# Row stores by all 16 channels, and a partition with every second row of a half block, in a 2048 x 2048 equivariant convolution

**Trace summary.** The page is one execution under the profiler, slowest core; times in us unless marked ns, Lnnn a source line. Parts: engine busy times, 40 slices in busy tenths (PEclk is TensorE's granted clock), DMA queues, the critical chain, the costliest instruction groups (busy, mean ns, idle before and its releaser), DMA issues. The chain is left out here.

```text
span 3115.8 us, 31519 instructions
## 1 busy us (share of the span) xinstructions
PE 2015.6 (65%) x5594; PEld 691.5 (22%) x5594; DVE 2399.9 (77%) x2102; ACT 1294.0 (42%) x2840; POOL 1699.0 (55%) x2756
## 2 busy tenths in 40 slices
PE   6667666766666656766666666667666765666664
PEld 0000000022222222222222222222222222222222
DVE  7777777768988888888789889888988993454442
ACT  4666666643333333333333333333333333333333
POOL 0000000006767776777677778777677785566566
PEclk7666666668888888888788888888888887887887
DMA  9999999979989999999999999999999999888886
GB/s 404 421 422 421 421 422 421 421 181 247 256 227 256 258 241 255 239 254 248 237 245 254 265 235 259 256 261 267 246 246 247 271 276 224 185 182 181 199 168 97
DMA packets 571707, 842.79 MB, mean 270 GB/s; under 512 B 178190, under 2 KB 473102, under 8 KB 538766
## 3 DMA queue, kind: packets, MB, share of 16 engines
q1 hardware_dynamic: 195856, 421.88, 38.7%
q0 software_dynamic: 220160, 270.38, 35.7%
q10 hardware_dynamic: 155518, 148.97, 20.0%
HBM read 570.75 MB, written 268.44 MB: 269 GB/s over the span
## 5 line engine op out<-in xcount | busy, mean ns | idle before, releaser
L326 POOL DMA_DIRECT2D out<-result x2304 | 1435.2, 623 | 1272.3 <-ACT result L447 851.4
L527 PE MATMUL psum<-mixed_in,mix 128*128 128x512 f32 x2304 | 1323.0, 728 | 831.8 <-ACT result L447 634.5
L447 ACT ACTIVATE result<-psum,per_row_now 128x256 f32<-128x256 f32 x2304 | 869.3, 488 | 1336.3 <-issue 891.5
L619 DVE STREAM_TRANSPOSE mixed_in<-turned 64x2048 f32<-64x2048 f32 x288 | 1057.5, 3672 | 30.3 <-PE psum L533 23.2
L718 DVE STREAM_TRANSPOSE turned<-result 64x2048 f32<-64x2048 f32 x224 | 824.0, 3679 | 215.0 <-ACT result L447 115.8
L527 PEld LDWEIGHTS psum<-mixed_in,mix 128*128 128x128 f32 x2304 | 519.2, 235 | 1526.5 <-issue 1352.8
L474 PE MATMUL psum<-turned,result 128*32 128x512 f32 x2048 | 426.0, 921 | 216.2 <-DMA turned<-in_x 216.2
L574 DVE BATCH_NORM_STATS2 result<-turned 128x6 f32<-128x512 f32 x640 | 394.7, 679 | 0.0
L330 POOL DMA_DIRECT2D out<-turned x448 | 263.7, 589 | 137.0 <-issue 119.8
L533 PE MATMUL psum<-along_now,spread 96*128 96x512 bf16 x1152 | 297.0, 379 | 8.5 <-ACT along_now L418 8.5
L385 ACT ACTIVATE mixed_in<-turned 128x2048 bf16<-128x2048 f32 x96 | 183.4, 1910 | 230.5 <-DMA turned<-in_x 230.4
(11 more groups left out here) (94 smaller groups left out, 112.3 us busy)
## 6 DMA issues: line engine op xcount, KB each, us to landing
turned<-in_x SPq DMA_DIRECT2D x256, 1024.0 KB, 14.3
turned<-in_x SPq DMA_DIRECT2D x576, 256.0 KB, 11.6
out<-result POOLq DMA_DIRECT2D x2304, 64.0 KB, 6.4
mixed_in<-in_x ACTq DMA_DIRECT2D x568, 256.0 KB, 9.4
out<-turned POOLq DMA_DIRECT2D x448, 256.0 KB, 7.9
mixed_in<-in_x SPq DMA_DIRECT2D x8, 256.0 KB, 10.1
result<-in_weights ACTq DMA_DIRECT2D x31, 1.0 KB, 5.8
result<-in_consts SPq DMA_DIRECT2D x1, 290.5 KB, 5.2
```

The lines of the kernel that those rows point to most:

```text
L326: pool.dma_start(rows, slot.rearrange("p (m s) -> p m s", s=B)).then_inc(direct_stored[kk % 2], 16)
L447: one = nc.scalar.activation(result[:, lo:lo + B], banks[:, m, :], ACT.Identity, bias=per_row_now[:, par, k * M_UNIT + m:k * M_UNIT + m + 1])
L527: nc.tensor.matmul(banks[j], mix[:, :], mixed_flat[:, lo:lo + BANK], start=True, stop=False, skip_group_check=True)
L619: v.transpose(unit_side(mixed_flat, UPPER, k), unit_strips(UPPER, par, k)).then_inc(turned_ready, 1)
```

**Starting point.**

| what | value |
|---|---|
| time, median of 3 (lowest to highest) | 3090.88 us (3064.34 to 3113.62) |
| time of the profiled execution | 3117.47 us |
| its span in the profile | 3115.8 us |
| TensorE's granted clock, mean | 0.796 of full speed |
| VectorE busy | 2399.9 us (77%) |
| TensorE matmul busy | 2015.6 us (65%) |
| GpSimd busy | 1699.0 us (55%) |
| ScalarE busy | 1294.0 us (42%) |
| moved by DMA | 842.79 MB, 270 GB/s over the span |

**Reference program.**

```python
def reference(x, L0_conv_weights, L0_conv_bias):
    # _gn: 8 groups of 2 channels, mean and variance over (2, 2048, 2048)
    # PARTITIONS: the 15 set partitions of {input i, input j, output i, output j}
    # each gives one einsum of the input (or its diagonal, row, column or total mean)
    # with a 16 x 16 weight matrix, spread to out[o, i, j]
    x = x + _L0_conv_ref(_gn(x), L0_conv_weights, L0_conv_bias)
    return x
```

**Modification.** Before, one of the 4 partitions of a channel held 64 adjacent rows of the block (a quarter), and a turn took one row of each quarter. Now the block is cut in two halves of 128 rows; two of a channel's four partitions belong to a half, one with its even rows and one with its odd rows. A turn's four rows are then two adjacent ones of either half. In the transposes the four values that belong together lay 64 apart in `turned`; now they are two runs of two adjacent values, 128 apart. Successive turns are two rows apart instead of one. A row of a block is 1 KB in memory as before, and successive rows of one load or store are now 16 KB apart instead of 8 KB.

The row stores of a piece were 16 DMAs, one for each channel, with 4 partitions x 16 rows (64 KB); now they are 4 DMAs, one for each of the four partitions of a channel, with 16 channels x 16 rows (256 KB), of the same shape as the row loads. The tables of vectors and the addition on the diagonal follow the new order of rows.

```diff
@@
 Q = 4
+PAIR = 2
+APART = Q // PAIR
...
-PIECE_STORES = C * 16
+PIECE_STORES = Q * 16
@@
         def direct_dram(t, at_block, kk, rr):
             r, s = at_block
-            return t[:, bass.ds(r * B + (rr * M_BLOCK + kk * 2 * M_UNIT), 2 * M_UNIT), bass.ds(s * B, B)]
+            h, w = rr // PAIR, rr % PAIR
+            rows = t.rearrange("c (n w) s -> c n w s", w=PAIR)
+            return rows[:, bass.ds(r * (B // PAIR) + (h * M_BLOCK + kk * 2 * M_UNIT), 2 * M_UNIT), w, bass.ds(s * B, B)]
@@
         def unit_strips(base, par, k):
 
             v = turned[base:base + H, par, :].rearrange("p (b c r) -> p b c r", b=SB, c=C8)
-            return v.rearrange("p b c (q m) -> p m b c q", q=Q)[:, k * M_UNIT:(k + 1) * M_UNIT]
+            return v.rearrange("p b c (h m w) -> p m b (c h) w", h=APART, w=PAIR)[:, k * M_UNIT:(k + 1) * M_UNIT]
@@
             def store_piece(at_block, kk):
-                r, s = at_block
-                for c in range(C):
-                    rows = out[c, bass.ds(r * B, B), bass.ds(s * B, B)].rearrange("(q m) s -> q m s", q=Q)[:, kk * 2 * M_UNIT:(kk + 1) * 2 * M_UNIT, :]
-                    slot = result[UPPER + c * Q:UPPER + (c + 1) * Q, (kk % 2) * PIECE:(kk % 2 + 1) * PIECE]
-                    pool.dma_start(rows, slot.rearrange("p (m s) -> p m s", s=B)).then_inc(direct_stored[kk % 2], 16)
+                for rr in range(Q):
+                    pool.dma_start(direct_dram(out, at_block, kk, rr), piece_side(result, UPPER, kk, rr)).then_inc(direct_stored[kk % 2], 16)
@@
-            vec_m = vec.rearrange("p (r q m) -> p q r m", q=Q, m=M_BLOCK)
+            vec_m = vec.rearrange("p (r h m w) -> p h w r m", h=APART, m=M_BLOCK, w=PAIR)
...
-                nc.tensor.matmul(psum[:, 4, :], row_mix[:, rr, :], vec_m[:, rr, :], start=(rr == 0), stop=(rr == Q - 1))
+                nc.tensor.matmul(psum[:, 4, :], row_mix[:, rr, :], vec_m[:, rr // PAIR, rr % PAIR], start=(rr == 0), stop=(rr == Q - 1))
...
@@
-                lo = unit_cols(k) + k * M_UNIT
-                step = B + 1
+                lo = unit_cols(k) + k * M_UNIT * PAIR
+                step = B + PAIR
...
-                    "p m (q w) -> p m q w", q=Q)[:, :, :, 0]
-                v.tensor_tensor(here, here, diag_add[UPPER:P, :, :], ALU.add).then_inc(taken, 1)
+                    "p m (h n) -> p m h n", h=APART)[:, :, :, 0:PAIR]
+                v.tensor_tensor(here, here, diag_add[UPPER:P, :, :].rearrange("p m (h w) -> p m h w", w=PAIR), ALU.add).then_inc(taken, 1)
```

More of the change, by code:

```diff
@@ L508, in _ @@
             for rr in range(Q):
-                nc.tensor.matmul(psum[:, 4, :], row_mix[:, rr, :], vec_m[:, rr, :], start=(rr == 0), stop=(rr == Q - 1))
+                nc.tensor.matmul(psum[:, 4, :], row_mix[:, rr, :], vec_m[:, rr // PAIR, rr % PAIR], start=(rr == 0), stop=(rr == Q - 1))
             for rr in range(Q):
-                nc.tensor.matmul(psum[UPPER:P, 5, :], diag_mix[:, rr, :], vec_m[:, rr, :], start=(rr == 0), stop=(rr == Q - 1))
+                nc.tensor.matmul(psum[UPPER:P, 5, :], diag_mix[:, rr, :], vec_m[:, rr // PAIR, rr % PAIR], start=(rr == 0), stop=(rr == Q - 1))
             pe.wait_ge(means_ready, 1)
```

**Effect.** Slower: a run takes 2.9% more time than it did.

The kernel after takes 3178.29 us (median, 3174.39 to 3184.44), against 3078.5 us before in the same set of runs: a ratio of 1.0292, 95% interval 1.0245 to 1.034. It is slower by 2.9%; 2740 us were forecast. The profiled execution of the kernel before took 3117.47 us, 1.3% above that median, so the spans of the two profiles are 64 us apart and the medians 100 us.

A forecast was written before the change was run, and what follows sets the result against it. The prediction took the DMA engines as the bound: cheaper row stores would save 270 us in 28 pair blocks and 80 us in 8 diagonal blocks, 3091 - 350 = 2740 us, range 2570 to 2970.

The forecast's parts named there:

- That DMA decides: Pair stage: DMA engines, busy 97% at 255 GB/s, set the time, though VectorE is busy 743 of 840 us.
- The transpose: VectorE's transposes: 3.68 us falls to 2.7 us each, 43 us a block instead of 59; skill estimate 2.2 us.
- The price of a row store: Row stores: about 5.8 us per MB, derived on the diagonal; if 256 KB stores bring 3.5, each block sheds about 10 us.
- the forecast's second case: If a row store's DMA cost stays, DMA's 97% leaves only some 50 to 100 us to gain, about 3010 us.
- The sum by stage: 28 pair blocks go from 66 to 56 us each, saving 270 us; 8 diagonal blocks save 80 us; 2740 us in all.
- The named way to slower: Row stores over all channels cost 18% more per MB; 36 blocks take 4.4 us more each, 3250 us; slower: 0.06.

**Why the prediction was wrong.**

**The main cause.** The kernel became slower because its row stores in flight write closer together in memory. Each piece is stored by four DMAs that run at the same time: GpSimd issues them within 2.4 us, and one lands 9.2 us after its issue (median). Before, the rows of a piece lay in four quarters of the block; now two of the four stores write alternate rows of the same 32, and the other two those of another 32. With the rest of the change kept and the old order put back in loads and stores alike, the kernel took 3087.09 us, 0.9948 of before; with the new order in the stores alone it took 3209.42 us, 1.0356 of before, and with the new order in the loads alone 3068.24 us, 0.988. In the pair blocks the stores' queue went from 3.84 to 4.46 us for a MB with the new order in the stores alone (its share of the time of the 16 DMA engines, times the length of the stretch, over the MB that it moved), and on the diagonal, where it holds row stores alone, from 4.95 to 5.97. The step of 16 KB between the rows of one store is not the cause: with that step kept but the rows in between stored two pieces later, the time was 0.9881 of before. Four stores into 64 adjacent rows, without the step, took 1.2577 of before.

Two things stay open. These runs had the stores of a piece 512 KB apart, two by two interleaved at 8 KB, or 128 KB apart, so closeness is not told apart from a cost of particular distances, and what it is in the memory that they share, no run here shows. And in the kernel after, where the loads have the new order as well, the queues' times do not show the loss as such: the stores' queue took 3.92 us for a MB, the row loads 4.69 (4.42 with both in the old order), and the DMA engines were busy for 92% instead of 95% of the pair blocks. That the stores cause it rests on the runs in which one side was changed.

**That DMA decides: right, as far as the runs show.** The forecast took the DMA engines, busy for 97% at 255 GB/s in the pair blocks, as the bound, and not VectorE. With fast transposes as the only change, VectorE's busy time fell to 464 of 840 us, the DMA stayed at 96% and 255 GB/s, and the kernel took 1.0006 of before. VectorE's 743 busy of 840 us were not a second bound.

**The transpose: right in direction, and cheaper than the bound taken.** Forecast was 2.7 us by the rate of another VectorE pass; measured were 2.30 us instead of 3.68, 1.13 ns for an element. The Trainium skill's "Vector Engine (DVE) Microarchitecture Reference" (The SBUF access granule: adjacent pairs) states the full rate, 1.05 ns for an element, for runs of two adjacent words, an estimate of 2.2 us. The trace nearly agrees: its 2.30 us are some 0.15 us above that rate. VectorE then stood idle behind ScalarE for 882 us before the transposes back, and the kernel gained little: beside stores over all channels, fast transposes took the kernel from 1.0026 to 0.9948 of before in the old row order, and from 1.0478 to 1.0292 in the new one.

**The price of a row store: the step that failed.** The forecast derived 5.8 us of all engines per MB for the row stores of 64 KB, and let 256 KB bring that to 3.5, which was to free 350 us. No row showed a row store at 3.5; it was an "if" that went into the sum. On the diagonal, once the strip stores are done, the price can be read directly: before, the software queue had 36.8% of 450 us for 28.73 MB, 5.76 us per MB. With the larger stores alone it was 5.04, with fast transposes beside them 4.95, and in the kernel after, with the new row order, 5.20 (36.3% of 390 us for 27.25 MB). So the size was worth 0.7 to 0.8 us per MB, a third of the 2.3 that were taken. That 5.8 came out is partly luck: the stretch from 2500 us that it was derived from still held 60 us of pair blocks, which end at about 2560 us and not at 2490, and the loads, taken at 3.8, took 4.23 (rows) and 3.92 (strips) on the diagonal.

In the pair blocks, three quarters of the sum, the larger stores freed nothing. With them alone the packets of the stores' queue fell from 160,013 to 62,080 in 1680 us and its time from 3.85 to 3.79 us per MB, while the loads beside it became dearer: 4.38 instead of 4.15 us per MB for the row loads, 3.76 instead of 3.44 for the strip loads. Even the forecast's second case, some 3010 us if the price stayed, asked too much: without the new row order, the larger stores and the fast transposes together took 0.9948 of before.

**The sum by stage.** Forecast were 270 us less for the 28 pair blocks and 80 us less for the 8 diagonal blocks. Measured in the profiles: 124 us more and 53 us less. Larger stores and fast transposes in the old row order account for 61 us more and 65 us less; the new row order then added 63 and 13 (one profile each). The 61 us go with the stores: with these alone the pair blocks took 59 us longer, with fast transposes alone 5 us less. With the larger stores ScalarE's wait for stores fell from 286 to 35 us in a window of 1680 us, and TensorE's wait for row loads grew from 150 to 371. That the larger stores come at once and so delay the loads fits this, but was not tested by itself. The diagonal's gain fits the cheaper stores and the shorter issues (a block's row stores took GpSimd 40 us to issue before and 9 after), which no run separates.

**The named way to slower: it named the stores, with another cause.** It was that row stores over all channels cost 18% more, as row loads do against strip loads, for 3250 us. Stores over all channels alone took 1.0026 of before, and on the diagonal they were 13% cheaper for a MB, not 18% dearer. Which rows the stores write at one time was not considered; the diff shows it in the line that makes the rows of a DMA from `rr`.

**A theory of ours that fell too.** With TensorE's wait for row loads grown from 150 to 470 us, the suspects were the loads: in their new order, or late because fast transposes free the strip buffer at once and strip loads then stand in front of them. With the new order in the loads alone the kernel took 0.988 of before, and with fast transposes alone that wait was 171 us. Most of the wait's growth came with the larger stores, which cost no time over the whole kernel (371 us with these alone, 358 with fast transposes beside them); from there the new order in the stores alone made it 503.5 us, in the loads alone 417. The engine waits for the load, and the length of that wait does not tell what the kernel lost.

**What to carry to other kernels.**

Where the DMA engines are busy for 96 to 97%, as here, look for what they take for a MB before making an engine faster (1.60 times as fast a transpose took 1.0006 of before when it came alone), and show a price per MB from a row before it goes into a sum. Ask too what the other queues pay: cheaper stores made the loads dearer here. When a layout of partitions is changed, write down which addresses the stores in flight cover together: at equal size, count and step, four stores into one run of 64 rows instead of four places took the time from 0.99 to 1.26 of before. A wait names the transfer that came last, not the one that filled the engines; to find that, change one direction at a time.

**What the runs showed of the hardware that was not expected.**

- Stores in flight at the same time took longer the fewer separate places in memory they wrote to, in the four patterns tried: with row stores alone in the queue, 4.71 to 4.95 us of all engines for a MB with four places 64 rows (512 KB) apart, 5.97 with two places of two interleaved stores each, 8.46 with one run of 64 rows. Adjacent rows were the worst case, not the best.
- A queue's time for a MB depends on what runs beside it: with the new order in the row loads alone, these went from 4.42 to 5.31 us for a MB in the pair blocks, and the stores, unchanged, from 3.84 to 3.14, at no loss of time. Why was not settled.
- A DMA issue on GpSimd took 566 ns for 256 KB and 623 ns for 64 KB: its time did not grow with size.
